# Graph attention on one core: whole row blocks of the adjacency per load, 13 of 24 tiles turned by DMA, and the sum over V with P as the stationary operand

## The chip, the cores and the metric

The kernel runs on one core of a Trainium2 chip. The metric is the device time of one execution in microseconds (us). Engines are named as in the profile: PE (TensorE, its weight loads are PEld), DVE (VectorE), ACT (ScalarE), POOL (GpSimd) and SP (SyncE, which only issues DMAs here).

## The reference, cut to what matters

`x` is 6144 x 128, `adj` 6144 x 6144 int32 with about 0.26% ones, V (`L0_gnn_input`) 6144 x 128 and the weight W 128 x 128, all but `adj` in fp32.

```python
h = jnp.maximum(_layernorm(x, axis=-1), 0.0)
anchor_adj = jnp.einsum('md,de,ne->mn', h, weight, V)
scores = jnp.where(adj > 0, anchor_adj, NEG_PAD)
atten = softmax(scores / 0.07, axis=1)
return x + atten @ V
```

## The kernel before

**Tiling.** The 48 row blocks of 128 rows are taken two at a time: 24 pairs j, with the two blocks b = 0, 1 (called A and B). The 6144 columns are 6 units u of 1024 columns, a unit is 4 tiles a of 256 columns, a tile is 2 chunks c of 128 columns. A pair takes STEPS = 24 steps g, and G = 24 j + g counts them over the whole kernel. Each engine has a program of its own, written out step by step. The generator `at(G, first, every, count)` says which (pair, unit) is due at step G, and the constants at lines 62 to 75 are such first steps, counted from the start of the pair. Semaphores alone hold the engines together.

**What happens to a pair.** In every step PE makes 512 columns of scores of one block (lines 477 to 479). Each fp32 number is split into two fp16 parts, so these are three matmuls of 512 columns (high x high, low x high, high x low). After two steps a unit is complete in one of the two halves of `ps_scores`. DVE turns the int32 adjacency into a mask (line 791) and adds scores and mask into `probs` with the row maximum (line 810); PE may overwrite the half only when that is done (line 473). ACT takes the exponentials in place with row sums (line 635). The 24 tiles of P then have to be turned, so that the long axis lies on the partitions. This goes in one of two ways, chosen by `crosses(u, a)`:

- Tiles 0 and 1 of every unit (12 per pair) are turned by PE with four fp32 transposes into one of two slots of `ps_pt` (line 493). ACT copies them out as fp16 (`pt_hi`, line 614), and DVE subtracts for the rest (`pt_lo`, line 831).
- Tiles 2 and 3 (12 per pair) are first split into fp16 `planes` by ACT (line 627, two copies) and POOL (line 417, two subtractions), and then turned by a DMA transpose of 256 KiB that SP issues (line 316), in rings of six slots for source and result. Their product is made from step PV_DMA = STEPS + 11 on, ten steps after the step of their issue.

**The product with V** (`multiply_tile`, lines 497 to 521). The part of V is the stationary operand and the turned P, 256 rows wide for both blocks, the moving one. A tile takes 2 chunks x 3 matmuls of 256 columns:

```python
acc = ps_out[:, j % 2, 0, :]
nc.tensor.matmul(acc, v_hi[:, v], hi, start=(p == first_of[j] and c == 0), stop=False)
nc.tensor.matmul(acc, v_lo[:, v], hi, start=False, stop=False)
last = nc.tensor.matmul(acc, v_hi[:, v], lo, start=False, ...)
```

So the sum of a pair is out transposed. It is scaled and copied out by ACT at step COPY (`copy_out_t`, line 642), turned back by PE with two transposes at TURN_OUT (`turn_out`, line 542), and DVE multiplies by 1/row sum and adds x at FINISH (line 846, two instructions). SP stores it (line 322).

**Other parts of the order.** In a step PE's program runs: scores, `turn_tile`, `multiply_tile`, `turn_out`, and at g = Q_TURN = 18 `transpose_h` for the next pair, into `ps_out` (line 448), which ACT reads at g = 19 (`scale_h`, lines 603 and 606). Each matmul has its own weight load. DVE runs in a step: mask, statistics of x, `split_lo`, `add_mask`, `row_max`, `finish`, `invert_sum`. SP runs: adjacency load, DMA transposes, x load, store. The adjacency is loaded 3 units (1.5 MiB) at a time into four slots (`load_adj`, line 306), one load every six steps. The load issued at G = 6k + 1 waits for the masks of step 6k - 1 and is first read 17 steps later. All DMAs go through SP's one queue.

## Time and profile before

| | |
|---|---|
| median of 3 runs | 944.15 us (944.12 to 944.35) |
| profiled execution: its own time | 944.38 us |
| profiled execution: span, first to last instruction | 942.4 us |
| mean granted TensorE clock | 0.994 |
| PE, DVE, ACT, POOL busy | 97%, 85%, 77%, 59% |
| HBM | 157.35 MB read, 3.15 MB written |

The page gives the share of the span in which an engine works, its costliest groups of instructions and what each waited for. A matmul's recorded duration includes its way through the array and overlaps the next one. What it costs is the distance from its start to the start of the next. Step numbers are not in the profile; a step is found by its scores (line 477).

### The profile page before, as it was taken

To read this page: it belongs to the slowest core of one execution; us is meant where nothing else is said; L and a number is where in the kernel's file an instruction comes from. 1 tells how busy PE (TensorE), PEld (TensorE's weight loads), DVE (VectorE), ACT (ScalarE), POOL (GpSimd) and SP (SyncE) were. 2 spreads that over 40 slices of the span, in tenths; PEclk is the share of its full clock that TensorE was granted. 3 is DMA by queue.
4 is the path that set the end of the run, shared out by engine and by line. 5 is a ranking of instruction groups with operands and counts; after the bars stand their busy time and mean duration, and the time that the engine had idled before them with its cause. 6 is when DMAs were issued, how large, how long until landed. Compare 5 with 4: busy or idle time off the path is not lost. (4 is left out here: it accounts for less than half of the span.)

```text
span 942.4 us, 19391 instructions
## 1 busy us (share of the span) xinstructions
PE 916.2 (97%) x6519; PEld 665.6 (71%) x6519; DVE 803.7 (85%) x1533; ACT 724.8 (77%) x1562; POOL 551.7 (59%) x846
## 2 busy tenths in 40 slices
PE   7769999999999999999999999999999999999997
PEld 4336777777777777777777777777777777777776
DVE  5779888889889888888898898988888988989863
ACT  5778877777777777877777777778777778777785
POOL 4687646656556566466565565564665655655444
PEclk9989999999999999999999999999999999999999
DMA  9659999999999999999999999999999999999856
GB/s 308 244 185 265 258 263 254 265 247 292 272 249 262 249 279 272 282 271 245 264 246 306 234 259 254 269 258 274 264 281 279 240 279 242 265 268 255 166 98 111
DMA packets 329476, 237.29 MB, mean 252 GB/s; under 512 B 306336, under 2 KB 315808, under 8 KB 317344
## 3 DMA queue, kind: packets, MB, share of 16 engines
q1 hardware_dynamic: 329376, 236.04, 102.4%
q8 instruction: 52, 0.85, 0.4%
q14 instruction: 48, 0.39, 0.2%
HBM read 157.35 MB, written 3.15 MB: 170 GB/s over the span
## 5 line engine op out<-in xcount | busy, mean ns | idle before, releaser
L417 POOL TENSOR_TENSOR planes<-probs,planes 128x256 f16<-128x256 f32 x576 | 415.2, 743 | 344.6 <-ACT planes L627 344.6
L810 DVE CUSTOM_DVE_ANT_0 probs<-ps_scores,adj_in,s_unscale 128x1024 f32<-128x1024 f32 x288 | 368.6, 1280 | 24.8 <-PE ps_scores L479 7.6
L635 ACT ACTIVATE probs<-probs,exp_bias 128x1024 f32<-128x1024 f32 x288 | 331.8, 1152 | 10.9 <-DVE exp_bias L825 10.9
L614 ACT CAST pt_hi<-ps_pt 128x512 f16<-128x512 f32 x288 | 168.2, 584 | 180.8 <-PE ps_pt L493 179.4
L831 DVE TENSOR_TENSOR pt_lo<-ps_pt,pt_hi 128x512 f16<-128x512 f32 x288 | 197.8, 687 | 87.7 <-ACT pt_hi L614 87.1
L477 PE MATMUL ps_scores<-ut_hi,h_hi 128*128 128x512 f16 x576 | 220.3, 382 | 7.7 <-DVE unit_max L810 4.8
L478 PE MATMUL ps_scores<-ut_lo,h_hi 128*128 128x512 f16 x576 | 220.1, 382 | 0.0
L479 PE MATMUL ps_scores<-ut_hi,h_lo 128*128 128x512 f16 x576 | 219.9, 382 | 0.0
L791 DVE TENSOR_SCALAR adj_in<-adj_in 128x1024 f32<-128x1024 int32 x288 | 217.6, 756 | 0.0
L627 ACT CAST planes<-probs 128x256 f16<-128x256 f32 x576 | 203.2, 403 | 0.0
L493 PEld LDWEIGHTS ps_pt<-ident,probs 128*128 128x128 f32 x1152 | 143.4, 141 | 53.1
L493 PE MATMUL ps_pt<-ident,probs 128*128 128x128 f32 x1152 | 172.8, 273 | 0.0
L517 PE MATMUL ps_out<-pt_hi,v_hi 128*128 128x256 f16 x576 | 157.0, 273 | 3.1 <-DVE pt_lo L831 3.1
L517 PE MATMUL ps_out<-planes_t,v_hi 128*128 128x256 f16 x576 | 157.0, 273 | 0.8 <-DMA planes_t<-planes 0.8
L518 PE MATMUL ps_out<-planes_t,v_lo 128*128 128x256 f16 x576 | 157.0, 273 | 0.0
L519 PE MATMUL ps_out<-planes_t,v_hi 128*128 128x256 f16 x576 | 157.0, 273 | 0.0
L519 PE MATMUL ps_out<-pt_lo,v_hi 128*128 128x256 f16 x576 | 157.0, 273 | 0.0
L518 PE MATMUL ps_out<-pt_hi,v_lo 128*128 128x256 f16 x576 | 157.0, 273 | 0.0
L479 PEld LDWEIGHTS ps_scores<-ut_hi,h_lo 128*128 128x128 f16 x576 | 56.7, 98 | 69.2 <-issue 2.1
L517 PEld LDWEIGHTS ps_out<-pt_hi,v_hi 128*128 128x128 f16 x576 | 56.3, 98 | 24.2 <-DVE pt_lo L831 2.4
L518 PEld LDWEIGHTS ps_out<-pt_hi,v_lo 128*128 128x128 f16 x576 | 56.4, 98 | 21.0
L518 PEld LDWEIGHTS ps_out<-planes_t,v_lo 128*128 128x128 f16 x576 | 56.4, 98 | 20.9
(74 smaller groups left out, 714.7 us busy)
## 6 DMA issues: line engine op xcount, KB each, us to landing
adj_in<-adj SPq DMA_DIRECT2D x94, 1536.0 KB, 7.4
planes_t<-planes SPq DMA_TRANSPOSE x288, 6.7
probs<-v SPq DMA_DIRECT2D x6, 512.0 KB, 7.9
adj_in<-adj SPq DMA_DIRECT2D x6, 512.0 KB, 8.7
y<-out_sb SPq DMA_DIRECT2D x24, 128.0 KB, 3.1
x_in<-x SPq DMA_DIRECT2D x5, 512.0 KB, 4.4
x_in<-x SPq DMA_DIRECT2D x1, 384.0 KB, 7.7
x_in<-x SPq DMA_DIRECT2D x1, 128.0 KB, 2.2
```

The source lines that it names most:

```text
L417: last = nc.gpsimd.tensor_tensor(planes[:, s, 1, :, b, :], p, planes[:, s, 0, :, b, :], ALU.subtract)
L477: nc.tensor.matmul(dst, h_hi[:, j % 2, rows_of], ut_hi[:, cols], start=True, stop=False)
L478: nc.tensor.matmul(dst, h_hi[:, j % 2, rows_of], ut_lo[:, cols], start=False, stop=False)
L479: last = nc.tensor.matmul(dst, h_lo[:, j % 2, rows_of], ut_hi[:, cols], start=False, stop=True)
L493: last = nc.tensor.transpose(ps_pt[:, t % 2, c, b, :], probs[:, slot[j, b, u], col:col + P], ident[:])
L517: nc.tensor.matmul(acc, v_hi[:, v], hi, start=(p == first_of[j] and c == 0), stop=False)
L518: nc.tensor.matmul(acc, v_lo[:, v], hi, start=False, stop=False)
L519: last = nc.tensor.matmul(acc, v_hi[:, v], lo, start=False, stop=(p == last_of[j] and c == CH_TILE - 1))
L627: nc.scalar.copy(planes[:, s, 0, :, b, :], p).then_inc(plane_hi_done, 1)
L635: nc.scalar.activation(piece, piece, ACT.Exp, bias=exp_bias[:, b:b + 1], scale=1.0, accum_out=unit_sum[:, b, u:u + 1]).then_inc(exp_done[b ...
L791: nc.vector.tensor_scalar(adj_in[:, s, t, :].bitcast(F32), adj_in[:, s, t, :], 0.0, MASKED, ALU.is_le, ALU.mult).then_inc(mask_ready, 1)
L810: nc.vector.tensor_tensor_reduce(out=probs[:, slot[j, b, u], :], in0=ps_scores[:, n % 2, :], in1=adj_in[:, n // ADJ_UNITS % ADJ_RING, n % ...
```

## The change

- The adjacency is loaded a whole row block (3 MiB) at a time into two slots; the load of G = 12k + 1 waits for the masks of step 12k - 1 and is first read 11 steps later.
- DMA_TILES: five units have two tiles turned by DMA, the sixth has three, so 13 go by DMA and 11 by PE. Their product moves from STEPS + 11 to STEPS + 15. The ring of results grows from six slots to nine; the ring of `planes` stays at six.
- In the product P is the stationary operand, and V's two parts, side by side in `v_pair`, are the moving one. A tile takes 2 chunks x 2 blocks x (one matmul of 256 columns with the high part of P, one of 128 columns with the low part): 8 matmuls and 1536 columns, where there were 6 and 1536. The sum comes out with rows on the partitions, in two halves (`ps_out[..., :D]` and `[..., D:]`).
- `copy_out_t` and `turn_out` are gone. `finish` is four DVE instructions, the second two waiting for the first, and moves from STEPS + 39 to STEPS + 42. `invert_sum` gets a third small instruction (the scale of V). The partial row sums have two places, and `invert_sum` of block A is two steps later.
- `transpose_h` writes a slot of `ps_pt`, so it waits for `pt_lo` of the tile before last, and the next `turn_tile` (two steps later) waits for `scale_h`.
- In a step PE multiplies the DMA-turned tile ahead of the PE-turned one. x has two slots and is loaded a pair later.

```diff
-ADJ_RING = 4
-ADJ_UNITS = 3
+ADJ_RING = 2
+ADJ_UNITS = 6
+TURNED_RING = 9
-X_RING = 3
+X_RING = 2
-DMA_TILES = (2, 2)
+DMA_TILES = (2, 2, 2, 2, 2, 3)
...
-    SPLIT_HI = {2: STEPS + 1, 3: STEPS + 3}
-    SPLIT_LO = {2: STEPS + 1, 3: STEPS + 3}
+    SPLIT_HI = {1: STEPS + 1, 2: STEPS + 1, 3: STEPS + 3}
+    SPLIT_LO = {1: STEPS + 1, 2: STEPS + 1, 3: STEPS + 3}
-    PV_DMA = STEPS + 11
-    COPY = PV_DMA + PER_UNIT * UNITS + 1
-    TURN_OUT = COPY + 2
-    FINISH = TURN_OUT + 1
+    PV_DMA = STEPS + 15
+    FINISH = PV_DMA + PER_UNIT * UNITS + 3
...
+    rows_tile = {j: sum(STEPS * i + TURN + PER_UNIT * u + a < STEPS * (j - 1) + Q_TURN for i, u, a in pe_tiles)
+                 for j in range(1, PAIRS)}
+    rows_of_tile = {t: j for j, t in rows_tile.items()}
...
-            return ps_scores[:, 1, :2 * P] if j == 0 else ps_out[:, (j + 1) % 2, 0, :]
+            return ps_scores[:, 1, :2 * P] if j == 0 else ps_tile(rows_tile[j])[:, :2 * P]
...
             def turn_planes(j, u, a):
...
-                if d >= PLANE_RING:
-                    sp.wait_ge(pv_done, place[dma_tiles[d - PLANE_RING]] + 1)
+                if d >= TURNED_RING:
+                    sp.wait_ge(pv_done, place[dma_tiles[d - TURNED_RING]] + 1)
...
             def transpose_h(j):
                 pe.wait_ge(norm_done, j + 1)
...
-                if j >= 3:
-                    pe.wait_ge(out_ready, j - 2)
+                if j >= 1 and rows_tile[j] >= 2:
+                    pe.wait_ge(pt_lo_done, rows_tile[j] - 1)
...
             def turn_tile(j, u, a):
...
+                if t in rows_of_tile:
+                    pe.wait_ge(h_scaled, 2 * rows_of_tile[t] + 2)
...
             def multiply_tile(j, u, a):
...
-                    nc.tensor.matmul(acc, v_hi[:, v], hi, start=(p == first_of[j] and c == 0), stop=False)
-                    nc.tensor.matmul(acc, v_lo[:, v], hi, start=False, stop=False)
-                    last = nc.tensor.matmul(acc, v_hi[:, v], lo, start=False,
-                                            stop=(p == last_of[j] and c == CH_TILE - 1))
+                    for b in range(2):
+                        rows_of = slice(b * P, (b + 1) * P)
+                        acc = ps_out[:, j % 2, b, :]
+                        first = p == first_of[j] and c == 0 and b == 0
+                        final = p == last_of[j] and c == CH_TILE - 1 and b == 1
+                        nc.tensor.matmul(acc, high[:, s, c, rows_of], v_pair[:, ch].rearrange("p h d -> p (h d)"),
+                                         start=first, stop=False)
+                        last = nc.tensor.matmul(acc[:, :D], low[:, s, c, rows_of], v_pair[:, ch, 0, :],
+                                                start=False, stop=final)
...
-            def turn_out(j):
...
                 for a in range(PER_UNIT):
+                    for jj, u in at(G, PV_DMA + a, PER_UNIT, UNITS):
+                        if crosses(u, a):
+                            multiply_tile(jj, u, a)
                     for jj, u in at(G, PV_PE + a, PER_UNIT, UNITS):
                         if not crosses(u, a):
                             multiply_tile(jj, u, a)
...
             def plane_hi(j, u, a):
...
                 if d >= PLANE_RING:
-                    act.wait_ge(planes_turned[s], 16 * (d // PLANE_RING))
+                    e = d - PLANE_RING
+                    act.wait_ge(planes_turned[e % TURNED_RING], 16 * (e // TURNED_RING + 1))
...
-            def copy_out_t(j):
...
             def invert_sum(j, b):
...
-                nc.vector.reciprocal(inv_sum[:, j % 2, b:b + 1], row_sum[:, b:b + 1]).then_inc(inv_ready, 1)
+                nc.vector.reciprocal(plain_inv[:, b:b + 1], row_sum[:, b:b + 1]).then_inc(inverse_ready, 1)
+                dve.wait_ge(inverse_ready, 2 * j + b + 1)
+                nc.vector.tensor_scalar(inv_sum[:, j % 2, b:b + 1], plain_inv[:, b:b + 1], v_unscale[:, 0:1], None,
+                                        ALU.mult).then_inc(inv_ready, 1)
             def finish(j):
-                dve.wait_ge(out_turned, j + 1)
+
+                dve.wait_ge(pv_done, last_of[j] + 1)
...
                 for b in range(2):
                     last = nc.vector.scalar_tensor_tensor(
-                        out=out_sb[:, b, :], in0=ps_out[:, j % 2, 1, b * P:(b + 1) * P],
-                        scalar=inv_sum[:, j % 2, b:b + 1], in1=x_pair(j)[:, b, :], op0=ALU.mult, op1=ALU.add)
+                        out=out_sb[:, b, :], in0=ps_out[:, j % 2, b, D:], scalar=inv_sum[:, j % 2, b:b + 1],
+                        in1=x_pair(j)[:, b, :], op0=ALU.mult, op1=ALU.add)
+                last.then_inc(half_ready, 1)
+                dve.wait_ge(half_ready, j + 1)
+                for b in range(2):
+                    last = nc.vector.scalar_tensor_tensor(
+                        out=out_sb[:, b, :], in0=ps_out[:, j % 2, b, :D], scalar=inv_sum[:, j % 2, b:b + 1],
+                        in1=out_sb[:, b, :], op0=ALU.mult, op1=ALU.add)
                 last.then_inc(out_ready, 1)
...
-                for jj, _ in at(G, EXP_A + PER_UNIT * (UNITS - 1) + 2, 1, 1):
+                for jj, _ in at(G, EXP_A + PER_UNIT * UNITS, 1, 1):
                     invert_sum(jj, 0)
```

## Rows read from the trace of the kernel before

**Rows 1.** The page, part 1: busy time, share of the span, instructions.
```profile
PE 916.2 (97%) x6519; PEld 665.6 (71%) x6519; DVE 803.7 (85%) x1533; ACT 724.8 (77%) x1562; POOL 551.7 (59%) x846
```
**Rows 2.** Busy time by stretch (start:end, length, engines, clock, DMA share, GB/s).
```profile
85.60:861.30 775.70, 775.70 (x5630) 570.89 (x5629) 691.68 (x1303) 604.14 (x1324) 454.37 (x694) 1.00 1.09 264
413.00:417.00 4.00, 4.00 (x32) 3.06 (x31) 3.45 (x8) 2.60 (x6) 1.48 (x2) 1.00 0.96 355
401.00:404.00 3.00, 3.00 (x24) 2.31 (x22) 2.50 (x4) 1.84 (x4) 2.67 (x6) 1.00 0.98 278
```
**Rows 3.** Timeline, PE: `transpose_h` of the second and of the last pair.
```profile
85.60 0.38 PE L448 MATMUL ps_out<-ident,h_norm 128*128 128x128 f32 x2
861.33 0.38 PE L448 MATMUL ps_out<-ident,h_norm 128*128 128x128 f32 x2
```
**Rows 4.** Timeline, PE, one step with a transposed tile (start, duration).
```profile
400.86 0.38 PE L477 MATMUL ps_scores<-ut_hi,h_hi 128*128 128x512 f16 x1
401.51 0.60 PE L493 MATMUL ps_pt<-ident,probs 128*128 128x128 f32 x4
401.95 0.27 PE L517 MATMUL ps_out<-pt_hi,v_hi 128*128 128x256 f16 x1
...
402.60 0.38 PE L477 MATMUL ps_scores<-ut_hi,h_hi 128*128 128x512 f16 x1
```
**Rows 5.** Timeline, weight loads and matmul right after an idle array.
```profile
937.77 0.10 PEld L517 LDWEIGHTS ps_out<-planes_t,v_hi 128*128 128x128 f16 x1 [1.12 <-DMA planes_t<-planes]
937.78 0.28 PE L517 MATMUL ps_out<-planes_t,v_hi 128*128 128x256 f16 x1 [0.84 <-DMA planes_t<-planes]
...
937.89 0.27 PE L518 MATMUL ps_out<-planes_t,v_lo 128*128 128x256 f16 x1
```
**Rows 6.** Groups by line (busy us, mean ns of one, idle before and its releaser).
```profile
L831 DVE TENSOR_TENSOR pt_lo<-ps_pt,pt_hi 128x512 f16<-128x512 f32 x288 | 197.8, 687 | 87.7 <-ACT pt_hi L614 87.1
L627 ACT CAST planes<-probs 128x256 f16<-128x256 f32 x576 | 203.2, 403 | 0.0
L417 POOL TENSOR_TENSOR planes<-probs,planes 128x256 f16<-128x256 f32 x576 | 415.2, 743 | 344.6 <-ACT planes L627 344.6
L846 DVE SCALAR_TENSOR_TENSOR out_sb<-ps_out,inv_sum,x_in 128x128 f32<-128x128 f32 x48 | 14.5, 345 | 5.9 <-PE ps_out L542 5.9
```
**Rows 7.** Timeline, DVE, PE and ACT, steps 18 to 20 of a pair.
```profile
419.39 0.37 ACT L606 ACTIVATE h_hi<-ps_out 128x256 f16<-128x256 f32 x1
419.52 1.29 DVE L810 CUSTOM_DVE_ANT_0 probs<-ps_scores,adj_in,s_unscale 128x1024 f32<-128x1024 f32 x1
420.20 0.38 PE L493 MATMUL ps_pt<-ident,probs 128*128 128x128 f32 x2
```
**Rows 8.** Timeline, DVE and PE, up to the next pair.
```profile
423.19 0.69 DVE L831 TENSOR_TENSOR pt_lo<-ps_pt,pt_hi 128x512 f16<-128x512 f32 x1 [0.87 <-ACT pt_hi L614]
...
425.00 0.08 DVE L810 DVE_READ_ACCUMULATOR2_ANT unit_max<- 128x1 f32 x1
...
425.63 0.38 PE L477 MATMUL ps_scores<-ut_hi,h_hi 128*128 128x512 f16 x1
```
**Rows 9.** A load, its reader; landing of loads, of transposes; SP's wait for POOL.
```profile
410.76 0.57 SPq L306 DMA_DIRECT2D adj_in<-adj  x1
427.60 0.69 DVE L791 TENSOR_SCALAR adj_in<-adj_in 128x1024 f32<-128x1024 int32 x1
DMA to landing us min/median/max: 6.2/7.4/14.1
DMA to landing us min/median/max: 3.0/6.7/10.5
SPq L316 <- POOL planes L417: 402.4, 180, 9.0
```
**Rows 10.** Timeline, PE and DVE: `turn_out` of pair 22, `finish` of pair 23.
```profile
922.74 0.44 PE L542 MATMUL ps_out<-ident,out_t 128*128 128x128 f32 x2 [1.04 <-ACT out_t L642]
939.64 0.61 DVE L846 SCALAR_TENSOR_TENSOR out_sb<-ps_out,inv_sum,x_in 128x128 f32<-128x128 f32 x2 [5.95 <-PE ps_out L542]
```

More of the change, by code:

```diff
@@ L95, in crosses @@
     def crosses(u, a):
-        return a >= PER_UNIT - DMA_TILES[u % 2]
+        return a >= PER_UNIT - DMA_TILES[u % len(DMA_TILES)]
     tiles = [(j, u, a) for j in range(PAIRS) for u in range(UNITS) for a in range(PER_UNIT)]
@@ L191, in gnn_attention @@
         adj_loaded = [sem(f"adj_loaded{s}") for s in range(ADJ_RING)]
-        planes_turned = [sem(f"planes_turned{s}") for s in range(PLANE_RING)]
+        planes_turned = [sem(f"planes_turned{s}") for s in range(TURNED_RING)]
         out_stored = sem("out_stored")
@@ L233, in gnn_attention @@
         inv_ready = sem("inv_ready")
-        out_t_copied = sem("out_t_copied")
-        out_turned = sem("out_turned")
+        half_ready = sem("half_ready")
+        inverse_ready = sem("inverse_ready")
         out_ready = sem("out_ready")
@@ L248, in u_full, with chunks_of @@
             return u_stage[:, h % U_RING * BANK:(h % U_RING + 1) * BANK]
+        def chunks_of(cols):
+            return cols.rearrange("p (c d) -> p c d", d=P)
         def ps_bound(u):
@@ L265, in ps_vt, with ps_tile @@
             return ps_pt[:, h % 2].rearrange("p c b m -> p (c b m)")
+        def ps_tile(t):
+            return ps_pt[:, t % 2].rearrange("p c b m -> p (c b m)")
         def ps_ut(h):
@@ L289, in load_first_adj @@
             def load_first_adj(u):
-                sp.dma_start(adj_in[:, u // ADJ_UNITS, u % ADJ_UNITS], blocks_of(adj)[0, 0, :, u * UNIT:(u + 1) * UNIT]
+                sp.dma_start(adj_in[:, 0, u], blocks_of(adj)[0, 0, :, u * UNIT:(u + 1) * UNIT]
                              ).then_inc(first_adj_loaded[u], 16)
@@ L300, in load_adj @@
             def load_adj(k):
-                block, first = k * ADJ_UNITS // UNITS, k * ADJ_UNITS % UNITS * UNIT
                 s = k % ADJ_RING
@@ L306, in load_adj @@
                 sp.dma_start(adj_in[:, s].rearrange("p t n -> p (t n)"),
-                             blocks_of(adj)[block // X_BLOCKS, block % X_BLOCKS, :, first:first + ADJ_UNITS * UNIT]
+                             blocks_of(adj)[k // X_BLOCKS, k % X_BLOCKS]
                              ).then_inc(adj_loaded[s], 16)
@@ L407, in v_remainder @@
                     cols = slice(u * UNIT + c, u * UNIT + c + TILE)
-                    last = nc.gpsimd.tensor_tensor(v_lo[:, cols], v_stage[:, cols], v_hi[:, cols], ALU.subtract)
+                    chunks = slice(cols.start // P, cols.stop // P)
+                    last = nc.gpsimd.tensor_tensor(v_pair[:, chunks, 1, :], chunks_of(v_stage[:, cols]),
+                                                   v_pair[:, chunks, 0, :], ALU.subtract)
                 last.then_inc(v_lo_done, 1)
@@ L537, in add_v_magnitudes @@
                                  ).then_inc(v_bound_ready, 1)
-            def turn_out(j):
-                pe.wait_ge(out_t_copied, j + 1)
-                for b in range(2):
-                    last = nc.tensor.transpose(ps_out[:, j % 2, 1, b * P:(b + 1) * P], out_t[:, b * P:(b + 1) * P],
-                                               ident[:])
-                last.then_inc(out_turned, 1)
             def transpose_v(h):
@@ L587, in _ @@
                             multiply_tile(jj, u, a)
-                    for jj, u in at(G, PV_DMA + a, PER_UNIT, UNITS):
-                        if crosses(u, a):
-                            multiply_tile(jj, u, a)
-                for jj, _ in at(G, TURN_OUT, 1, 1):
-                    turn_out(jj)
                 if g == Q_TURN and j + 1 < PAIRS:
@@ L674, in split_v @@
                 act.wait_ge(v_scaled, u + 1)
-                nc.scalar.copy(v_hi[:, cols], v_stage[:, cols]).then_inc(v_hi_done, 1)
+                chunks = slice(u * UNIT // P, (u + 1) * UNIT // P)
+                nc.scalar.copy(v_pair[:, chunks, 0, :], chunks_of(v_stage[:, cols])).then_inc(v_hi_done, 1)
             copy_wt()
@@ L700, in _ @@
                             plane_hi(jj, u, a)
-                for jj, _ in at(G, COPY, 1, 1):
-                    copy_out_t(jj)
                 if g == Q_SCALE and j + 1 < PAIRS:
@@ L788, in make_mask @@
                 else:
-                    loads = k // ADJ_RING + (1 if s >= UNITS // ADJ_UNITS else 0)
-                    dve.wait_ge(adj_loaded[s], 16 * loads)
+                    dve.wait_ge(adj_loaded[s], 16 * (k // ADJ_RING + s))
                 nc.vector.tensor_scalar(adj_in[:, s, t, :].bitcast(F32), adj_in[:, s, t, :], 0.0, MASKED,
```

43 lines of the change are left out of this document (16 added, 27 removed).

## The prediction

> **What bounds the kernel now.** I read the busy times first. PE is busy 97% of the span, DVE 85%, ACT 77%, POOL 59% [rows 1]. Busy PE proves little, since records overlap, so I looked at whether PE ever waits. In the stretch from 85.60 to 861.30 us it has no gap at all, at full granted clock, 1.00, the level of 2.4 GHz [rows 2]. The same instruction of the second and of the last pair stands 775.73 us apart [rows 3]. That is 21 pairs of 36.94 us.
>
> Then I took one step apart by its starts [rows 4]. Three score matmuls of 512 columns: 400.86 to 401.51, 0.65 us (0.216 each). Four transposes: to 401.95, 0.44 us (0.109 each). Six V matmuls of 256 columns: to 402.60, 0.65 us (0.109 each). A pair has 24 times 0.65, 12 times 0.44, 24 times 0.65, and four single transposes (`transpose_h`, `turn_out`) of 0.109. The sum is 15.6 + 5.28 + 15.6 + 0.44 = 36.9 us, the measured period. So in steady state PE's own instructions set the time to the last tenth, and everything else is hidden. A microsecond less on PE per pair is worth 24 us, until another engine is next.
>
> **PE's terms.**
> - One tile fewer is turned by PE: -0.44 us per pair.
> - `turn_out` goes: -0.22.
> - The product keeps its columns (1536 a tile), but is cut into 8 matmuls instead of 6. From 512 columns at 0.216 and 256 at 0.109, a column costs 0.418 ns and a matmul some 2 ns on top, so 128 columns should cost 0.0555. A tile is then 4 x (0.109 + 0.0555) = 0.658 against 0.654: +0.1 per pair.
> - The two transposes of `transpose_h` stay.
>
> Together -0.56 us per pair, a period of 36.4.
>
> **The price that no row shows** is that of a 128-column fp16 matmul whose successor has new weights. The load runs under the matmul before it, which now lasts half as long in every second case. A load is recorded with 0.10 us, above 0.0555. Bounds: 0.0533 (128 columns at 2.4 GHz, nothing on top) and 0.109, what a 128-column fp32 transpose costs here with its load [rows 4]. I take 0.0555, because the record is mostly latency. After an idle stretch a load starts at 937.77 and its matmul at 937.78; the next matmul starts at 937.89, 0.11 later, as in a full stream [rows 5]. Had the exposed load held the array for 0.10, this distance would be 0.2. It cost 0.01 to 0.02, which fits under 0.055. The Trainium skill ("TensorE: Matmul & The Clock Gate", section on the back-to-back issue gap) speaks against the change: in a real stream of load and matmul pairs it gives about 81 ns per matmul of 128 columns. Worked out from that page, as an estimate, the change would cost 96 x 0.0255 = 2.4 us more per pair. The same sentence gives 131 ns at 512 columns, where this trace has 216 [rows 4], so its pair of figures does not describe this stream.
>
> **DVE.** Per pair one `split_lo` goes (-0.69), `finish` grows by two instructions (+0.69), and two third steps of `invert_sum` on a single column add about 0.3 with their waits, an estimate from the 0.08 that the reading of one such column takes [rows 6, 8]. DVE is busy 691.68 of 775.70 us [rows 2], 32.9 a pair, and would be at 33.2 of 36.4. The place matters more: `finish` now stands at step 18 with 1.4 us, ahead of the mask work that starts at 419.52 [rows 7]. This shifts DVE by 1.4, of which 0.87 is taken by its idle time before the `split_lo` at 423.19. The rest, 0.53, would just fit the margin: the unit whose masking ends at 425.08 has 0.55 us until PE wants its bank at 425.63 [rows 8]. I take nothing. Bounds: a gain is excluded, since PE waits for nothing now, and the loss is 0.5 us per pair if that margin is used up by something else.
>
> **ACT and POOL.** ACT loses one copy of `ps_pt` and `copy_out_t`, gains two `planes` copies of 0.40 at most: about even, at 77%. POOL gains two of 0.74, 1.5 us per pair, and idles 344.6 us before just these [rows 6]. Both cost nothing. The new wait of `turn_tile` for `scale_h` stands two steps behind `transpose_h`: ACT ends `h_hi` at 419.76, PE starts the next tile at 420.20 [rows 7]. 0.44 us of margin, nothing added, and behind it all of PE would queue.
>
> **DMA and SP.** A transpose is 262144 bytes; in a stretch of transposes 278 GB/s flow, 0.94 us each, in a stretch of one load 355, 8.9 us per 3 MiB [rows 2]. Two loads, 13 transposes and some 0.9 for x and y (256 KiB a pair) make 30.9 us of 36.4. That is the lower bound. The upper one: the engines' share is 1.09 already [rows 2]; if all 36.94 us of a pair were needed, the twelve transposes would take (36.94 - 17.7) / 12 = 1.6 us each, and a thirteenth would bring the pair to 38.5. I take a value near the lower, since SP waits 402 us in total for POOL [rows 9], with nothing left to issue. A load issued at 410.76 is first read at 427.60; it would land 4.4 us (the added 1.5 MiB at 355 GB/s) later than the median of 7.4, at 11.8 of 16.8 us. A transpose behind it lands some 11 us after issue, up to 15 (10.5 is the longest now [rows 9]); its reader on PE stands 14 steps, 21 us, behind. Nothing is added.
>
> **The ends.** Tiles turned by DMA are multiplied four steps later, so about three more stand behind the last scores. The chain that ends the kernel is ACT, POOL, the last transpose, its product and `finish`. The last unit now has three such tiles: +1.3 us on POOL. In return PE's wait of 1.04 for `copy_out_t` of pair 22 goes, and between the last product and `finish` (begun at 939.64) ACT's copy and PE's two transposes go, against two more DVE steps [rows 10]. Net 0, within 1.5 either way.
>
> **The sum.** 24 x -0.56 = -13.4 us. The profiled execution took 944.38 us (0.23 above the median of the runs, 944.15, so it is typical): 931.0 us, -1.4%. Differences below about 0.2%, 2 us, can't be told from none here.
>
> **The rivals.**
> - *The weight load paces the short matmul* (slower). Place: each of the 96 short matmuls of a pair. It breaks even where such a matmul takes 0.0555 + 0.56 / 96 = 0.061 us. Were the recorded 0.10 the price, the pair would gain 96 x 0.0445 = 4.3 us, and the kernel would take 931 + 103 = 1034; every nanosecond above 0.0555 is worth 96 x 24 ns = 2.3 us. For it: the record. Against it: [rows 5]. Chance 0.11. This is also the case of the page's 81 ns.
> - *The DMA queue becomes the bound.* A pair takes what two loads and 13 transposes take on SP's one queue. It decides above 36.4 us; at 37.5 the kernel takes 931 + 24 x 1.1 = 957, at the upper bound of 38.5 it takes 981. For it: share 1.09, and a load twice as long ahead of everything. Against it: SP's idle time. It would show as DVE waiting for `adj_in`. Chance 0.10, a third of it close enough to 36.94 to look like no change.
> - *PE meets small waits* (for DVE's mask after the longer `finish`, or for `scale_h`), 0.1 to 0.5 us per pair: 933 to 943. Margins of 0.55 and 0.44 [rows 7, 8] speak against it. Chance 0.12.
> - That the columns of the product stay the same is no hidden loss: the gain is claimed for the transposes alone, and those counts are certain.
>
> **Numbers.** Forecast 0.67, rivals 0.11, 0.10, 0.12. Faster by over 0.2%: 0.67 + 0.11 + 0.01 = 0.79; the same: 0.05; slower: 0.16. Low end: 0.0533 for the short matmul saves another 0.2 per pair, and the tail may give 1: 926. High end: small waits included, 942. The slower cases stay outside.
>
> **What would show it.** Starts 0.055 to 0.056 us behind each 128-column matmul; `transpose_h` of successive pairs 36.4 us apart; no wait of PE between them; DVE never waiting for `adj_in`; transposes landing some 5 us later in the median. Wrong if the short matmul's distance is above 0.06, or if the period exceeds the sum of PE's distances.

## The result, and the profile after

The changed kernel takes 937.63 us in the median of 17 runs (934.07 to 944.85); the kernel before, on the same chip, 944.18 (942.7 to 944.9). The ratio is 0.9939, 95% interval 0.9921 to 0.9956: faster by 0.6%, 6.55 us, where 13.15 were forecast. One thing was not forecast at all: the runs of the kernel before lie within 2.2 us, those of the changed one spread over 10.8. The profiled execution took 934.83 us, span 933.0. It lies near the lower end of its runs, 2.8 us under their median, so its trace shows only part of what the median run suffers.

The page, part 1. As against [rows 1], PE is busy 12.5 us less, DVE 10.3 and POOL 43.4 us more, ACT 3.4 less:

```profile
PE 903.7 (97%) x7527; PEld 664.4 (71%) x7527; DVE 814.0 (87%) x1605; ACT 721.4 (77%) x1562; POOL 595.1 (64%) x894
```

Then the questions of the prediction, in its order. First the period: the timeline of PE, `transpose_h` of pair 2 and of the last pair. The 21 pairs between take 765.45 us, 36.45 each, where [rows 3] had 36.94:

```profile
85.93 0.39 PE L456 MATMUL ps_pt<-ident,h_norm 128*128 128x128 f32 x2
851.38 0.39 PE L456 MATMUL ps_pt<-ident,h_norm 128*128 128x128 f32 x2
```

Next the price that no row could show, on PE's timeline of one step with a transposed tile. From a matmul of 256 columns (L529) to the short one behind it are 0.11 us, from the short one (L531) to the next 0.05 or 0.06, two together 0.165. The product of a tile takes 0.66 us (405.81 to 406.47), where six matmuls took 0.65 [rows 4]:

```profile
404.72 0.38 PE L485 MATMUL ps_scores<-ut_hi,h_hi 128*128 128x512 f16 x1
...
405.37 0.60 PE L503 MATMUL ps_pt<-ident,probs 128*128 128x128 f32 x4
405.81 0.27 PE L529 MATMUL ps_out<-v_pair,planes_t 128*128 128x256 f16 x1
405.92 0.22 PE L531 MATMUL ps_out<-v_pair,planes_t 128*128 128x128 f16 x1
405.97 0.27 PE L529 MATMUL ps_out<-v_pair,planes_t 128*128 128x256 f16 x1
...
406.47 0.38 PE L485 MATMUL ps_scores<-ut_hi,h_hi 128*128 128x512 f16 x1
```

Busy time by stretch (start:end, length, then PE, PEld, DVE, ACT, POOL, granted clock, DMA share, GB/s). PE has no gap in the steady part, at full clock. The second row is the inside of one adjacency load, the third four transposes that SP issues one right after the other (and the store of y):

```profile
85.60:861.30 775.70, 775.70 (x6599) 577.30 (x6598) 708.93 (x1382) 609.60 (x1342) 500.91 (x746) 1.00 1.08 273
376.00:382.00 6.00, 6.00 (x53) 4.48 (x52) 5.67 (x12) 4.89 (x12) 3.50 (x5) 1.00 0.99 393
386.50:391.90 5.40, 5.40 (x47) 3.85 (x46) 5.20 (x10) 4.14 (x9) 3.17 (x6) 1.00 0.95 196
```

The waits between 90 and 890 us (total, times, longest). The first two were to be absent: ACT waits for transposes to free a slot of `planes`, and DVE, four times, for the adjacency. PE is touched for 0.4 us only:

```profile
ACT planes L631 <- DMA planes_t<-planes: 10.2, 10, 1.9
DVE adj_in L786 <- DMA adj_in<-adj: 1.8, 4, 0.9
PEld ps_scores L485 <- DVE unit_max L805: 0.4, 2, 0.2
```

The DMA issues (count, KB, median us to landing):

```profile
adj_in<-adj SPq DMA_DIRECT2D x47, 3072.0 KB, 11.2
planes_t<-planes SPq DMA_TRANSPOSE x312, 4.0
```

A load lands in 11.2 us, as forecast (11.8). A transpose lands in 4.0 in the median, where it was 6.7 [rows 9] and was to be some 5 us more. Which transposes the median counts explains that. Here are two issued right behind a load, from 372.3 to 379 us, and then four issued between 386 and 392 us, in the same view as [rows 9]:

```profile
DMA to landing us min/median/max: 10.9/11.8/12.7
DMA to landing us min/median/max: 3.2/3.3/3.3
```

The first two of the transposes behind each load land late, in 11.3 and 10.1 us in the median of the steady part, as forecast (11). The others land in 3.3 to 4.1. Loads of 1.5 MiB came four to a pair, so 67% of the transposes of before stood in these two places; now it is 31%, and the median falls among the others. It says nothing of how full the queue is. That shows in the time from the end of POOL's `planes` to the issue of their transpose: 1.1 us in the median before, 3.0 now. In SP's queue it looks like this:

```profile
372.32 0.65 SPq L314 DMA_DIRECT2D adj_in<-adj  x1
373.06 11.15 SPq L323 DMA_TRANSPOSE planes_t<-planes  x3
384.26 2.16 SPq L329 DMA_DIRECT2D y<-out_sb  x1
386.51 5.37 SPq L323 DMA_TRANSPOSE planes_t<-planes  x4
391.93 0.57 SPq L288 DMA_DIRECT2D x_in<-x  x1
392.56 0.44 SPq L314 DMA_DIRECT2D adj_in<-adj  x1
```

and the instructions on `planes_t` in SP's queue, from 372.3 to 379 us and then over the whole span (duration in ns, least, median, most):

```profile
L323 SPq DMA_TRANSPOSE planes_t<-planes x2: 1243/4850/8457, 373.1 to 374.4; - x2
L323 SPq DMA_TRANSPOSE planes_t<-planes x312: 1231/1289/9726, 66.0 to 924.1; - x156
```

The second transpose behind the load, issued at 374.4, holds SP for 8.46 us, until about when the load is in. Its planes were ready before it began. The four that come after the store leave at 1.34 us each (5.37 / 4), then comes the next load. In the kernel before the longest such instruction was 6.8 us. SP's queue works off its backlog just in time for the next load.

How just, DVE's timeline shows: the load of 392.56 is needed at the mask of 404.66, and is late for it.

```profile
404.66 0.93 DVE L786 TENSOR_SCALAR adj_in<-adj_in 128x1024 f32<-128x1024 int32 x1 [0.49 <-DMA adj_in<-adj]
```

The ends. The start of pair 2's `transpose_h` went from 85.60 [rows 3] to 85.93, and from the last `transpose_h` to the end of the span are 81.62 us (933.0 - 851.38) where there were 81.07 (942.4 - 861.33).

### The profile page after: what moved, and what is told of

Same layout as the page of the kernel before. It is cut to its first block and busy times, and to the rows that moved or that the text cites. A ratio compares the mean times of both kernels' runs of the same rounds, so it can differ in the third digit from the quotient of the medians.

```text
span 933.0 us, 21523 instructions
## 1 busy us (share of the span) xinstructions
PE 903.7 (97%) x7527; PEld 664.4 (71%) x7527; DVE 814.0 (87%) x1605; ACT 721.4 (77%) x1562; POOL 595.1 (64%) x894
## 5 line engine op out<-in xcount | busy, mean ns | idle before, releaser
L426 POOL TENSOR_TENSOR planes<-probs,planes 128x256 f16<-128x256 f32 x624 | 451.8, 749 | 293.2 <-ACT planes L631 293.2
L826 DVE TENSOR_TENSOR pt_lo<-ps_pt,pt_hi 128x512 f16<-128x512 f32 x264 | 180.6, 684 | 70.6 <-ACT pt_hi L617 69.6
L529 PE MATMUL ps_out<-v_pair,planes_t 128*128 128x256 f16 x1248 | 238.2, 273 | 1.4 <-DMA planes_t<-planes 1.4
L531 PE MATMUL ps_out<-v_pair,planes_t 128*128 128x128 f16 x1248 | 222.1, 219 | 0.0
L529 PE MATMUL ps_out<-v_pair,pt_hi 128*128 128x256 f16 x1056 | 203.3, 273 | 4.3 <-DVE pt_lo L826 4.2
L531 PE MATMUL ps_out<-v_pair,pt_lo 128*128 128x128 f16 x1056 | 189.1, 219 | 0.0
L529 PEld LDWEIGHTS ps_out<-v_pair,planes_t 128*128 128x128 f16 x1248 | 122.1, 98 | 30.8 <-DMA planes_t<-planes 1.6
L531 PEld LDWEIGHTS ps_out<-v_pair,planes_t 128*128 128x128 f16 x1248 | 122.1, 98 | 20.0
L529 PEld LDWEIGHTS ps_out<-v_pair,pt_hi 128*128 128x128 f16 x1056 | 103.5, 98 | 31.8 <-DVE pt_lo L826 2.7
L531 PEld LDWEIGHTS ps_out<-v_pair,pt_lo 128*128 128x128 f16 x1056 | 103.5, 98 | 17.1
L485 PEld LDWEIGHTS ps_scores<-ut_hi,h_hi 128*128 128x128 f16 x576 | 56.5, 98 | 23.9 <-DVE unit_max L805 10.3
## 6 DMA issues: line engine op xcount, KB each, us to landing
adj_in<-adj SPq DMA_DIRECT2D x47, 3072.0 KB, 11.2
```

The costliest lines, as they stand in the source:

```text
L426: last = nc.gpsimd.tensor_tensor(planes[:, s, 1, :, b, :], p, planes[:, s, 0, :, b, :], ALU.subtract)
L485: nc.tensor.matmul(dst, h_hi[:, j % 2, rows_of], ut_hi[:, cols], start=True, stop=False)
L529: nc.tensor.matmul(acc, high[:, s, c, rows_of], v_pair[:, ch].rearrange("p h d -> p (h d)"), start=first, stop=False)
L531: last = nc.tensor.matmul(acc[:, :D], low[:, s, c, rows_of], v_pair[:, ch, 0, :], start=False, stop=final)
L826: nc.vector.tensor_tensor(pt_lo[:, t % PT_RING], ps_pt[:, t % 2], pt_hi[:, t % PT_RING], ALU.subtract).then_inc(pt_lo_done, 1)
```

## The experiments

Theories are lettered as in the expectations; each says there what it holds. Labels that were run together were on the same chip (e1 to e4, e5 to e8, e9 to e11, e12 to e15), with the kernel before beside them at 944.5, 944.36, 944.42 and 944.23 us. "Steady part" is 21 pairs, from pair 2's `transpose_h` to the last one. It is the difference of the first and last start of the 44 matmuls, 0.1 us more than the 21 pairs, since the last start is the second matmul of its pair; 21 times the undisturbed 36.44 is 765.2. A dash is not read. The interval of e4 is that of its two fastest executions; its median is 12% above before.

| run | edit | median us (range, n) | ratio to before [95%] | steady part |
|---|---|---|---|---|
| e1 | none | 936.96 (935.56 to 941.71, 6) | 0.9929 [0.9909, 0.9948] | 767.5 |
| e2 | 1.5 MiB loads | 959.77 (956.22 to 962.72, 5) | 1.0147 [1.0130, 1.0164] | 793.7 |
| e3 | 12 tiles by DMA | 941.42 (939.70 to 942.05, 5) | 0.9965 [0.9954, 0.9977] | 773.8 |
| e4 | loads issued by ACT | 1059.0 (1032.4 to 1101.0, 6) | 1.0967 [1.0934, 1.0999] | - |
| e5 | before, with 3 MiB loads | 944.51 (942.44 to 945.64, 10) | 0.9995 [0.9985, 1.0005] | - |
| e6 | 1.5 MiB loads and 12 tiles | 941.64 (941.12 to 942.69, 6) | 0.9963 [0.9950, 0.9976] | 773.8 |
| e7 | loads a step earlier | 940.31 (937.16 to 947.08, 12) | 0.9956 [0.9936, 0.9976] | 774.3 |
| e8 | half of each row block loaded | 934.52 (933.59 to 934.91, 4) | 0.9885 [0.9867, 0.9903] | 765.5 |
| e9 | planes ring 7, result ring 8 | 936.14 (935.21 to 937.56, 4) | 0.9908 [0.9893, 0.9924] | 768.5 |
| e10 | product 4 steps earlier | 934.84 (934.38 to 936.23, 4) | 0.9900 [0.9887, 0.9914] | 765.8 |
| e11 | e10 and 12 tiles | 939.05 (938.74 to 940.84, 5) | 0.9949 [0.9936, 0.9961] | 773.9 |
| e12 | none | 936.85 (934.07 to 939.73, 6) | 0.9925 [0.9911, 0.9940] | 768.6 |
| e13 | e10 again | 934.29 (932.88 to 935.35, 4) | 0.9897 [0.9883, 0.9911] | 765.6 |
| e14 | e10 and e8 | 934.51 (932.63 to 935.55, 4) | 0.9897 [0.9884, 0.9910] | - |
| e15 | e10, planes ring 8, result ring 7 | 933.96 (932.74 to 934.97, 4) | 0.9893 [0.9880, 0.9906] | 765.6 |

### e1: the changed kernel again

No edit; this asks what a less lucky execution looks like.

> The changed kernel once more, for a second profile. Theory A (the one queue): SP issues a transpose right behind each 3 MiB load, is blocked by it for 6 to 8 us, works off its backlog at 1.3 us per transpose and so issues the next load 2 to 5 us after its slot is free; the load then lands just when DVE wants it. Then times spread over 934 to 945 us, and a longer one shows more DVE waits for adj_in and PE gaps behind them, with the short matmul still at 0.056 us. Theory B (PE itself is uneven, or the clock): the spread comes with a lower clock or longer matmul distances, adj_in on time.

Its steady part, from the instructions of `transpose_h` (first and last start), and its waits from 90 to 890 us:

```profile
L456 PE MATMUL ps_pt<-ident,h_norm x44: 272/275/280, 85.4 to 852.9; 128*128 128x128 f32 x44
```

```profile
ACT planes L631 <- DMA planes_t<-planes: 23.6, 18, 2.5
...
DVE adj_in L786 <- DMA adj_in<-adj: 2.8, 5, 1.3
```

852.9 - 85.4 = 767.5, less the 0.1, is 2.2 us more than 21 undisturbed pairs. Some pairs take 36.6 to 37.1, the others 36.44. The distances between PE's starts are as before and the clock is full, so the excess is not in PE's instructions; both waits for the DMA queue are longer, and in this stretch PE now loses time to them.

### e2: the old load size with 13 transposes

```diff
-ADJ_RING = 2
-ADJ_UNITS = 6
+ADJ_RING = 4
+ADJ_UNITS = 3
```

(with the load's slices and counts as in the kernel before)

> The changed kernel with 1.5 MiB loads in four slots, as before; 13 transposes and the new product stay. Theory A: loads are 17 steps ahead again, DVE never waits for adj_in, PE has its period of 36.44 us, and the runs agree within 1 us at 934 us or a little below. Theory C (13 transposes are too much for the DMA engines whatever the load's size): still spread over 934 to 945.

```profile
L457 PE MATMUL ps_pt<-ident,h_norm x44: 272/275/281, 85.1 to 878.8; 128*128 128x128 f32 x44
```

```profile
ACT planes L632 <- DMA planes_t<-planes: 46.3, 34, 3.6
...
PE ps_scores L486 <- DVE unit_max L807: 18.1, 14, 1.9
```

```profile
planes_t<-planes SPq DMA_TRANSPOSE x312, 6.6
```

Slower than the kernel before by 1.5%, 22.8 us above e1: the opposite of Theory A. The adjacency is never late here (it is in 10 us and more ahead of its mask), DVE does not wait for it, and yet the mean pair takes 37.8 us (793.7 / 21). ACT waits for transposes, POOL and DVE follow, and PE waits for DVE. This is the prediction's second rival, a DMA queue that bounds the period, as it looks without the large load; only the sign named for it, DVE waiting for `adj_in`, is not the one that came. It shows that the 3 MiB load is not the cost of this change but what makes its thirteenth transpose possible.

### e3: twelve tiles by DMA, the large loads kept

```diff
-DMA_TILES = (2, 2, 2, 2, 2, 3)
+DMA_TILES = (2, 2, 2, 2, 2, 2)
```

> The changed kernel with 12 transposes by DMA and 12 tiles on PE; 3 MiB loads stay. PE's sum is 0.44 us per pair more, 36.88, so 944.5 - 24 x 0.1 = about 942 us at best. Theory A (blocking behind the long load): the load's slack stays short, but one transpose fewer gives SP 1.3 us per pair, so it is about steady at 943 to 945. Theory C: steady at 942 to 945 too, with slack back to over 10 us.

```profile
L456 PE MATMUL ps_pt<-ident,h_norm x44: 272/275/280, 85.0 to 858.8; 128*128 128x128 f32 x44
```

36.84 a pair, in every pair, with no wait for a DMA from 90 to 890 us. By PE's own terms 36.44 + 0.44 = 36.88 was due, so a tile less on PE is worth 0.40 here and not quite 0.44. The range is 2.3 us instead of 5.7 to 10.8: the disturbance belongs to the thirteenth transpose.

### e4: the loads on ACT's queue

```diff
-                if odd == 0 and ADJ_RING <= k + ADJ_RING - 1 < 2 * UNITS // ADJ_UNITS * PAIRS:
-                    load_adj(k + ADJ_RING - 1)
...
+            def load_adj(k):
+                s = k % ADJ_RING
+                act.wait_ge(masked_done, ADJ_UNITS * (k - ADJ_RING + 1))
+                act.dma_start(adj_in[:, s]...).then_inc(adj_loaded[s], 16)
```

(the same loads, issued at the end of ACT's step instead of in SP's)

> The changed kernel with the 3 MiB loads issued by ACT on its own queue, at the same step. Theory A: no transpose stands behind a load on SP any more, the load goes out within 2 us of its slot being free, slack over 4 us, period 36.44, 932 to 935 us and steady. Theory C: the same bytes and packets on the same 16 engines, so the spread stays.

```profile
ACT planes L628 <- DMA planes_t<-planes: 113.7, 27, 19.0
...
DVE adj_in L793 <- DMA adj_in<-adj: 21.7, 5, 7.3
```

```profile
149.20 0.71 ACT L628 CAST planes<-probs 128x256 f16<-128x256 f32 x2 [18.98 <-DMA planes_t<-planes]
```

9.7% slower by its two fastest executions, 12% in the median; no theory expected that. Loads land as before (11.0 us in the median), but single transposes wait very long: one issued at 114.67, 0.3 us ahead of a load on the other queue, landed at 149.1, 34 us later, and ACT, in need of its slot, stood still for 19 us. Two queues that share the same 16 DMA engines did not share them evenly here. Why is open. The Trainium skill ("DMA: Bandwidth & Descriptors", rules for kernel authors) says that a transpose next to ordinary DMAs needs nothing; it speaks of the data, and this run of the time.

### e5: the large loads in the kernel before

```diff
-ADJ_RING = 4
-ADJ_UNITS = 3
+ADJ_RING = 2
+ADJ_UNITS = 6
```

> The kernel before with nothing changed but the loads: 3 MiB in two slots. PE's sum stays 36.94 us per pair, 12 transposes. Theory D (a 3 MiB load streams faster than two of 1.5 MiB, 383 against 333 GB/s, and so frees 2 us of DMA time per pair): PE still bound, the same time as before within 1 us, load slack 4 to 7 us, DMA idle time up. Theory A (blocking behind the long load hurts): products of the transposed tiles, ten steps behind, come late, PE waits, 946 to 960.

No change, 0.9995 [0.9985, 1.0005]. From its DMA issues:

```profile
planes_t<-planes SPq DMA_TRANSPOSE x288, 3.7
```

Alone the load size buys nothing, since PE waits for nothing. But it makes room: from 85.60 to 861.30 us no packet of a load, a transpose, x or y is under way in 5.5% of the time, where it was 0.5%. The median landing of a transpose, 3.7 us, is as low as that of the changed kernel, whose queue is full.

### e6: only the new product

e2's and e3's edits together: small loads, twelve tiles, and so the product, `finish` and the rest of the change alone.

> The kernel with 1.5 MiB loads and 12 transposes, as before, but with the new product, the new finish and the wider distance to the transposed tiles. PE's sum is 36.84 against 36.94: 24 x 0.10 = 2.4 us, some 942 us. Theory D: the DMA queue needs about 36.5 us per pair in this form, so it is near its limit too, and 942 to 944 with some spread is possible. Rival: the queue does not matter with 12 transposes, steady at 941.5 to 942.5.

941.64 us, steady part 773.8, as e3. So the change less its thirteenth tile is worth 2.7 us (944.36 - 941.64), or 3.1 with the large loads (e3), so the load size matters little with twelve tiles. The period went from 36.94 to 36.84; `turn_out` gone (-0.22) and the product's cut (+0.12 to 0.14) say -0.08 to -0.10 a pair, about 2 in 24 pairs.

### e7: the load one step earlier

```diff
-                k, odd = divmod(G - 1, 2 * ADJ_UNITS)
+                k, odd = divmod(G, 2 * ADJ_UNITS)
```

> The changed kernel with the load's place in SP's program one step earlier, ahead of the transpose that becomes due in that step. Theory A (the load goes out late because it stands behind SP's backlog): 1.3 us more slack, DVE no longer waits for adj_in, median 934 to 935 and little spread. Theory D (the queue as a whole has no time left): the load's gain is the transposes' loss, median within 1.5 us of 937, ACT waits longer for planes_t.

```profile
ACT planes L631 <- DMA planes_t<-planes: 62.6, 35, 3.9
```

The load comes earlier, and the kernel is no faster: the median is above that of all three sets of the changed kernel, on other chips, with intervals that overlap, and the range is as wide as their widest (10 us). DVE's wait for the adjacency was what Theory A put the loss to. With the load earlier it is nearly gone, 0.4 us, and ACT's wait for transposes takes its place, 62.6 us instead of 23.6 in e1. What the load gains the transposes lose: it is one resource, and the order in it only chooses who waits. Theory A falls in the form that it had, the late load; the queue as a whole remains.

### e8: half of every row block

From the third load on only the first 3072 columns are loaded (the mask of the others is stale, so the sums are over other edges); every other instruction is kept.

```diff
-                              blocks_of(adj)[k // X_BLOCKS, k % X_BLOCKS]
+                              blocks_of(adj)[k // X_BLOCKS, k % X_BLOCKS, :, :cols]
```

> The changed kernel with only the first half of each row block loaded from the third block on (the other half keeps the adjacency of an older block, so the output is of other edges). All instructions, 13 transposes and the order stay; 1.5 MiB, about 4 us of DMA time per load, is gone. Theory D (the time missing against the forecast is the DMA queue at its limit): median 932 to 934, spread under 1 us, no wait of ACT for planes_t or of DVE for adj_in. If it stays at 936 to 938, the missing time is at the two ends of the kernel and the spread has another cause.

```profile
L457 PE MATMUL ps_pt<-ident,h_norm x44: 272/276/280, 85.7 to 851.2; 128*128 128x128 f32 x44
```

With about half of the load's bytes gone from the queue no engine waits for a DMA, the steady part is 765.5, the range 1.3 us. The median is 934.52, 2.3 to 3.1 us below that of the changed kernel in its three sets of runs. That is the price of the queue in the median, as far as runs on different chips can tell. It leaves 934.5 - 931.0 = 3.5 us of the forecast's miss to PE's terms and the ends.

### e9: one slot moved from the results to `planes`

```diff
-PLANE_RING = 6
-TURNED_RING = 9
+PLANE_RING = 7
+TURNED_RING = 8
```

> The changed kernel with seven slots for planes and eight for their transposes, in place of six and nine (the same memory). Theory D1 (the queue's mean demand just fits, and what costs time is its jitter, which ACT meets as waits for planes_t): ACT's waits of 10 to 24 us vanish, median 935 to 936. Theory D2 (the mean demand is above 36.44 us in the slower executions): the waits only move, median 937 to 938, spread as wide as before.

```profile
DVE adj_in L786 <- DMA adj_in<-adj: 25.3, 18, 3.9
```

ACT's wait for transposes is down to 0.9 us. DVE's wait for the adjacency has grown from 2.8 us (e1) to 25.3. ACT's short ring had held the transposes back, and the load profited; now the transposes come sooner and the load is late. The sum is no better, within the intervals: 936.14. The ring was no cause, only the place where the wait showed.

### e10, e11: the product of the turned tiles four steps earlier

```diff
-    PV_DMA = STEPS + 15
+    PV_DMA = STEPS + 11
```

(`finish`, which is placed relative to it, moves four steps as well; e11 has e3's edit too)

> The changed kernel with the product of DMA-turned tiles ten steps behind their issue (PV_DMA = STEPS + 11, as before) in place of fourteen. Theory E (the four steps cost time at the two ends: in pair 1 PE has less to do and waits instead, and three more tiles stand at the end): where PE does not wait, 1 to 3 us less. Against it stands that a transpose behind a 3 MiB load lands up to 15 us after its planes are ready, and ten steps are 15.2 us: PE waits for planes_t in some pairs, 936 to 945.

> The same with 12 transposes and 3 MiB loads, where the queue has time left. PE's sum is 36.84 us per pair. Theory E: 1 to 3 us below the 941.4 of the same kernel with fourteen steps, that is 938.5 to 940.5, steady, with no PE wait for planes_t. If it stays at 941.4, the distance costs nothing at the ends.

```profile
ACT planes L631 <- DMA planes_t<-planes: 5.0, 7, 1.3
```

The line is e10's. It takes 934.84 with a range of 1.9 us; the periods are nearly all 36.44. With twelve tiles the same edit gives 939.05 (e11) against 941.42 (e3, on another chip, the kernel before within 0.1 us), and there the tail behind the last pair's first scores is 1.3 us shorter. So two explanations were open for e10: a shorter tail, or a quieter queue.

### e12 to e15: which of the two, and the best version

e12 is the changed kernel a third time, e13 repeats e10 beside it, e14 is e10 with e8's half loads, and e15 is e10 with the rings 8 and 7:

```diff
-PLANE_RING = 6
-TURNED_RING = 9
+PLANE_RING = 8
+TURNED_RING = 7
```

> The changed kernel once more, on the same chip as the next three. 935 to 942 us, median near 937, ACT waits for planes_t or DVE for adj_in in the slower executions.

> PV_DMA = STEPS + 11 once more beside it. If the gain of 2 us is real, the medians are 1.5 to 3 us apart again; if it was the chip or chance, under 1.

> PV_DMA = STEPS + 11 with half of each row block loaded (output of other edges), so that the DMA queue has time left. Beside the 934.5 of the same with fourteen steps. Theory E (the ends): 932.0 to 933.5. Theory F (the shorter distance helps because the queue is less strained, not at the ends): 934.5, no difference.

> PV_DMA = STEPS + 11, eight slots for planes and seven for their transposes. With ten steps of distance seven results suffice. Theory D1 (jitter, met by ACT): ACT never waits for planes_t, but nothing then holds back the loads' slack, which falls to 0 as with seven slots; median 934 to 935.5.

The waits of e12, and below them that of e13:

```profile
ACT planes L631 <- DMA planes_t<-planes: 28.0, 20, 2.8
...
DVE adj_in L786 <- DMA adj_in<-adj: 4.9, 8, 1.7
```

```profile
ACT planes L631 <- DMA planes_t<-planes: 1.9, 2, 1.5
```

The medians are 2.6 us apart on one chip, their intervals just touch at 0.9911, and e10 came out about as low as e13. Steady part 768.6 in e12, 765.6 in e13; the tail is 39.1 in both. Half the load's bytes bring e14 nothing beyond e13 (934.51 and 934.29), and it equals e8 (934.52). With 13 tiles, then, the earlier product helps by a quieter queue and not at the ends. Why four steps do that is not shown. With them the store and `finish` come to stand in other steps of the pair, and the slots of the results come free earlier; no run isolates either.

e15 is the fastest, 933.96 us, 1.1% under the kernel before and 2.9 under e12 on its chip. It is level with e13, within the intervals. No engine waits for a DMA between 90 and 890 us.

## Why the prediction was right, and where it was wrong

**Direction and mechanism of the gain: right.** PE's instructions set the period before and after; a tile less on PE and no `turn_out` bring it down. The period is 36.44 where 36.4 was forecast.

**The price of the short matmul: right.** 0.056 us against 0.0555, and at 0.056 the first rival is refuted. The recorded 0.10 of a weight load does not hold up the stream, as [rows 5] let one read. The Trainium skill ("TensorE: Matmul & The Clock Gate", back-to-back issue gap) gives 81 ns for 128 columns in a stream and names some 56 ns as the isolated case; here, in the full stream with new weights for every matmul, the 56 hold. The pair's term is -0.50 measured, against -0.56, and that is 0.06 x 24 = 1.4 us of the miss. In part it is the product, 4 x (0.109 + 0.056) - 0.654 = 0.006 a tile, 0.14 a pair and not 0.10, in part the tile, which is worth 0.40 (36.84 in e3 to 36.44) and not 0.44. Where the last of these hundredths goes is not shown.

**DVE, ACT, POOL: right.** `finish` with four instructions costs no wait in the steady part. The wait of `turn_tile` for `scale_h` keeps a margin (`h_hi` ends 1.72 us behind the start of `transpose_h`, the tile starts 2.18 behind it). Third rival, in its own form: absent in 90:890.

**"DMA and SP: nothing is added": this step failed.** It took a transpose at 0.94 us and a load at 355 GB/s, and had 5.5 us of a pair to spare. The loads were about right: from its first packet to its last one of 3 MiB takes 9.1 us in the median, against 8.9. The transposes were not. The stretch of 278 GB/s, from 401 to 404 us, that was taken for one of transposes [rows 2] lies behind the issue of a load, as the timeline of SP in before shows, and the packets' sizes say that 262 of the 278 were that load:

```profile
400.34 0.33 SPq L306 DMA_DIRECT2D adj_in<-adj  x1
...
412.51 5.44 SPq L316 DMA_TRANSPOSE planes_t<-planes  x2
418.00 0.57 SPq L322 DMA_DIRECT2D y<-out_sb  x1
```

Where transposes already stand queued behind a load, they do start 0.91 to 1.0 us apart. But where SP issues one after the other, it is 1.34, and its instruction alone takes 1.24 to 1.29 of that. This time on SP had no term in the sum, and neither had the 7.6 us in the median for which the second transpose behind a load holds SP. All told, in after transposes are under way in 53% of the steady part, 1.5 us for each, loads in 50%, both at once in 5.5%, and something in 99.7%: 36.3 of 36.44 us, where 30.9 were forecast. The upper bound, at 1.6 us a transpose, was the nearer one. Whether the engines or SP's issues fill the queue no run separates; the two distances above point to SP wherever no load is under way.

The value near the lower bound was chosen because SP waits 402 us for POOL [rows 9]. That view counts up to POOL's last signal before the end of SP's instruction, also when the instruction has long begun and the signal tells of a later tile. SP's idle time is what lies between its instructions: in the lines above 412.51 + 5.44 = 417.95, and the next begins at 418.00. From 85.60 to 861.30 us such gaps of more than 0.2 us add up to 47 us in before, 15 in after and 2 to 4 in e1, e2, e7, e9 and e12, but to 112 in e3, 128 in e5, 236 in e8, and 24, 56 and 41 in e10, e13 and e15. Where 13 transposes meet hardly a gap, some engine waits. (In e6 too they are 3 us, and with its twelve transposes no engine waits: a full queue alone costs nothing.)

From e5 an estimate: with the large loads and twelve transposes something is under way in 94.5% of 36.94 us, 34.9; one more at 1.34 to 1.5 makes 36.3 to 36.4, just under 36.44. With the small loads it is 99.5%, 36.8, and one more makes 38.1 to 38.3; e2 takes 37.8. The difference is in the loads. One of 1.5 MiB takes 5.6 us from first to last packet, so 3 MiB in two take 11.2 instead of 9.1. Inside the load of 376 to 382 us 393 GB/s flow; inside one of 1.5 MiB in e2, from 389 to 394 us, its start included:

```profile
389.00:394.00 5.00, 5.00 (x44) 3.74 (x43) 4.70 (x12) 3.89 (x11) 2.38 (x4) 1.00 0.96 298
```

So what came is not the second rival as it was priced, a longer period, but a queue with nothing left. That the change gains at all was in this respect luck of the prediction: its sum has no load size in it and would give 931 for e2 too, which takes 959.8. The queue's jitter is met where a ring is short (ACT) or a load just due (DVE), some executions lose nothing and some 10 us. In the median it is 3.1 us at most, by e8. The rule "the load lands at 11.8 of 16.8 us" failed in the same place: a load is issued late, behind the backlog, and of its margin less than 0.1 us is left at six of the 47 loads.

**"Transposes landing some 5 us later in the median": wrong**, 4.0 instead of 6.7. Behind a load they do land some 11 us after issue; but with half as many loads fewer of them stand there.

**The ends: the size was off.** Forecast 0 within 1.5 us, besides PE's gain in the first two pairs and the last. The spans' difference, 9.4 us, splits by [rows 3] and the rows of after into +0.33 up to pair 2's `transpose_h`, -10.28 in the steady part, and +0.55 behind it. With -0.56 a pair the forecast had -1.1, -11.8 and -0.6.

- *The start.* In the first pairs PE also waits for DVE, and a part of PE's time saved turns into a wait. This one, in the timeline of the changed kernel, is new:

```profile
81.12 0.39 PE L485 MATMUL ps_scores<-ut_hi,h_hi 128*128 128x512 f16 x1 [0.83 <-DVE unit_max L805]
```

  In addition PE's granted clock falls for some microseconds, toward the 1.2 GHz level in some executions (in after it is 0.57 from 68 to 72 us; in the 4 us before, PE was busy for 0.82 us). 64:76 us of after, and of e12, which had no such drop:

```profile
64.00:76.00 12.00, 8.11 (x48) 5.23 (x49) 8.88 (x15) 9.09 (x20) 11.38 (x21) 0.86 0.83 187
```

```profile
64.00:76.00 12.00, 8.07 (x61) 5.22 (x59) 9.74 (x17) 10.14 (x25) 11.38 (x20) 1.00 0.85 197
```

  With the drop pair 2's `transpose_h` starts at 85.2 to 85.9 us (after, e1, e8, e10, e11), without it at 83.8 to 85.3 (e3, e6, e7, e9, e12, e13, e15). The trace of before [rows 3] had none, with a clock of 1.00 in this stretch. So most of the 1.4 us missed at the start of after's trace goes with the drop that its execution met: e12, the same kernel without it, starts at 84.8, 0.8 earlier than before, where 1.1 were forecast. How often the other runs met it is not known.

- *The tail.* POOL turned out as forecast: three tiles at its end instead of two, 3.81 us instead of 2.57. The timeline of POOL in after, then in before:

```profile
919.69 3.81 POOL L426 TENSOR_TENSOR planes<-probs,planes 128x256 f16<-128x256 f32 x6 [0.83 <-ACT planes L631]
```

```profile
930.38 2.57 POOL L417 TENSOR_TENSOR planes<-probs,planes 128x256 f16<-128x256 f32 x4 [0.92 <-ACT planes L627]
```

  The return for it did not come. The last product of a turned tile, and `finish`:

```profile
928.57 0.28 PE L529 MATMUL ps_out<-v_pair,planes_t 128*128 128x256 f16 x1 [1.38 <-DMA planes_t<-planes]
...
929.45 0.61 DVE L845 SCALAR_TENSOR_TENSOR out_sb<-ps_out,inv_sum,x_in 128x128 f32<-128x128 f32 x2 [7.10 <-PE ps_out L531]
930.09 0.61 DVE L851 SCALAR_TENSOR_TENSOR out_sb<-ps_out,inv_sum,out_sb 128x128 f32<-128x128 f32 x2
```

  From that product's start to the end of the span are 4.43 us (933.0 - 928.57), and were 4.62 (942.4 - 937.78) [rows 5]. ACT's copy and two transposes less give 0.98 (0.88 instead of 1.86 to the first step of `finish` [rows 10]), the second half of `finish` takes 0.64 of it, and the last 0.15 is not accounted for. PE's wait of 1.04 for `copy_out_t` of pair 22 should have counted nothing. In before the last transpose was issued at 933.04, and POOL's planes for it were ready only at 932.95 (930.38 + 2.57), so without PE's wait it could have gone 0.1 us earlier at most.

**The account in whole.** Forecast -13.15 in the medians, measured -6.55. Of the 6.6 missing, about 3.1 are the queue (e8) and 1.4 PE's term; the rest, about 2, is put down to the two ends by difference. In e8, without the queue's waits, only the latter two are left, and 934.5 is what they give. The range, 926 to 942, held the median but not the three slowest of its 17 runs. The chance of 0.10 for the queue was too small.

## What to carry to other kernels

Before work is moved to a queue, measure how long the queue is free over a whole period, and check by the issues that a stretch holds the kind of transfer that you price. Count the issuing engine's own instructions too, and take its idle time from the gaps between them, not from a list of waits. A median landing time says little: it changes with how many transfers stand behind a long one. When a resource is full, moving one user forward (e7) or giving one a longer ring (e9) only changes who waits; what helps is less time per byte (here the larger transfer, worthless by itself in e5 and worth 22.8 us beside 13 transposes) or an order that fits. And a gain per iteration holds for the iterations that the same engine bounds: count the first and the last ones apart.

## What the runs showed of the hardware

- A load of 3 MiB (24 KiB a partition) takes 9.1 us from its first packet to its last in the median of after (344 GB/s; 393 from 376 to 382 us), one of 1.5 MiB (12 KiB a partition) 5.6 us in before and e2 (280 GB/s; 298 from 389 to 394 us of e2, 355 in [rows 2]). The page "DMA: Bandwidth & Descriptors" of the Trainium skill (rules for kernel authors) asks for 1 MiB or more; above that size there was still a difference here.
- A DMA transpose of 256 KiB from SBUF to SBUF takes SP 1.24 to 1.3 us to issue. Issued one by one they follow each other at 1.34 us, queued behind a load at 0.91 to 1.0. The second one behind a running 3 MiB load holds SP for 7.6 us in the median and up to 9.7, and with SP everything else that it issues.
- With the loads on ACT's queue a transpose on SP's took up to 34 us to land (e4).
- A matmul of 128 fp16 columns with new weights costs 0.056 us in this stream, where it alternates with one of 256 columns (0.109 us), at full clock.
- The same kernel can meet a stretch at half clock near its start, or not, from one execution to the next.
